# Turning the gathered rows of an expert block by transposing DMA transfers instead of TensorE and VectorE

### What does this kernel compute?

```python
def recurrence(x):                       # x: 8 x 4096 x 1024, f32
    xn = concat(rmsnorm(xl), rmsnorm(xr)) * split_scale
    K = sigmoid(xn @ Wk)
    u, g_in, g_out = split(xn @ Wugg, 3)
    h = scan(K, u * sigmoid(g_in) * (1 - K))
    return (h * sigmoid(g_out)) @ Wout + x

def experts(x):                          # D 1024, DFF 4096, 4 experts, top 2
    p = softmax(x @ Wr + br)
    top, idx = top_k(p, 2)
    h = gelu(einsum('bsd,edf->bsef', x, W1) + b1)
    y = einsum('bsef,efd->bsed', h, W2) + b2
    return sum(take(y, idx) * top / sum(top))

x = x + recurrence(layernorm(x))
x = x + experts(layernorm(x))
```

### Which lines change?

The transposes on TensorE (`transposes2`), the copies on VectorE (`evict_x`) and their semaphores go. ScalarE issues four transposing transfers per block, each turning one tile of 128 rows by 1024 from `xg` to `xT`, after the last gelu of the block before; for the first block, three output tiles before the end of the first stage. TensorE waits for their landing at the start of a block, and GpSimd's next gather waits for it in place of the TensorE transposes.

```diff
 # GpSimd, gather_x(b)
-                    gp.wait_ge(sem["p_x"], 4 * b)
+                    gp.wait_ge(sem["l_xT"], 64 * b)
 # GpSimd, block_rows(b)
                 gp.wait_ge(sem["l_xg"], 64 * min(b + 3, NB))
+                gp.wait_ge(sem["l_xT"], 64 * min(b + 2, NB))
 # VectorE
-            def evict_x(b):
-                base = 4 - 4 * (b % 2) if b > 0 else 0
-                for f in range(4):
-                    dv.wait_ge(sem["p_x"], 4 * b + f + 1)
-                    op(dv.tensor_copy(xT[:, 2 * f:2 * f + 2, :],
-                                      pbb[base + f][:, 0:1024].rearrange("p (k t) -> p k t", k=2)), "v_xT")
...
-                if t == NT - 4:
-                    dv.wait_ge(sem["p_a"], 4 * NU)
-                    evict_x(0)
...
-                if b + 1 < NB:
-                    evict_x(b + 1)
 # ScalarE
+            def transposes2(b):
+                if b == 0:
+                    ac.wait_ge(sem["p_a"], 4 * NU)
+                ac.wait_ge(sem["l_xg"], 64 * (b + 1))
+                for m in range(MT):
+                    ac.dma_start_transpose(out=xT[:, :, m * 128:(m + 1) * 128],
+                                           in_=xg[:, m, :]).then_inc(sem["l_xT"], 16)
             for t in range(NT - LAG, NT):
                 out_rows(t)
+                if t == NT - 3:
+                    transposes2(0)
...
                     ac.activation(h1[:, j, :], pb[base + j % 4][:, 0:512], AF.Gelu,
                                   bias=b1c[:, b % 2, j:j + 1]).then_inc(sem["a_ge"], 1)
+                if b + 1 < NB:
+                    transposes2(b + 1)
 # TensorE
-            def transposes2(b):
-                base = 4 - 4 * (b % 2) if b > 0 else 0
...
-                pe.wait_ge(sem["l_xg"], 64 * (b + 1))
-                for f in range(4):
-                    for k in range(2):
-                        for m in range(MT):
-                            kc = 2 * f + k
-                            i = pe.transpose(pbb[base + f][:, k * 512 + m * 128:k * 512 + (m + 1) * 128],
-                                             xg[:, m, kc * 128:(kc + 1) * 128], idb[:])
-                    i.then_inc(sem["p_x"], 1)
...
-                        if h == 0 and g == (3 if b == 0 else 2) and b + 1 < NB:
-                            pe.wait_ge(sem["a_ge"], JF * (b + 1))
-                            transposes2(b + 1)
                         if h == 1 and g == 0:
                             pe.wait_ge(sem["a_ge"], JF * (b + 1))
-                            if b + 1 < NB:
-                                pe.wait_ge(sem["v_xT"], 4 * (b + 2))
...
-                pe.wait_ge(sem["v_xT"], 4 * (b + 1))
+                pe.wait_ge(sem["l_xT"], 64 * (b + 1))
+                if b == 0:
+                    pe.wait_ge(sem["a_g"], 3 * NU)
+                    pe.wait_ge(sem["v_u"], NU)
```

More of the change, by code:

```diff
@@ L41 @@
         "l_xr0 l_xr1 l_xr2 l_xr3 st_y0 st_y1 st_y2 st_y3 st_h0 st_h1 cv0 cv1 cv2 cv3 st_t0 st_t1 "
-        "l_id0 l_id1 l_b1 l_b2 l_xg l_yg st_sc "
-        "g_iota p_a p_t1 p_o p_pos p_b1 p_x p_1 p_2 p_2p "
[2 rows of a table added]
         "a_own a_g a_f a_r1 a_x1 a_base a_r2 a_hi a_ex a_b1 a_ge "
         "v_own v_set v_x1 v_f v_st v_g8 v_u v_o v_wr v_add v_m2 v_dot v_mx v_mk v_first v_tab v_n v_sched "
-        "v_xT v_b2 v_ev v_y").split() + [f"l_r{i}" for i in range(R)]
+        "v_b2 v_ev v_y").split() + [f"l_r{i}" for i in range(R)]
 LAG = 5
@@ L1164, in positions @@
                 i.then_inc(sem["p_pos"], 1)
-            def transposes2(b):
-                base = 4 - 4 * (b % 2) if b > 0 else 0
-                if b == 0:
-                    pe.wait_ge(sem["a_g"], 3 * NU)
-                    pe.wait_ge(sem["v_u"], NU)
-                pe.wait_ge(sem["l_xg"], 64 * (b + 1))
-                for f in range(4):
-                    for k in range(2):
-                        for m in range(MT):
-                            kc = 2 * f + k
-                            i = pe.transpose(pbb[base + f][:, k * 512 + m * 128:k * 512 + (m + 1) * 128],
-                                             xg[:, m, kc * 128:(kc + 1) * 128], idb[:])
-                    i.then_inc(sem["p_x"], 1)
             pe.wait_ge(sem["v_set"], 9)
@@ L1189, in tensor_program @@
                     out_projection(what[1])
-                    if what[1] == NT - 4:
-                        transposes2(0)
                 elif what[0] == "B":
```

### What does the profiler show before the change?

The page is one execution under the profiler, slowest core; times in us unless marked ns, Lnnn a source line. Parts: engine busy times, 40 slices in busy tenths (PEclk is TensorE's granted clock), DMA queues, the critical chain, the costliest instruction groups (busy, mean ns, idle before and its releaser), DMA issues.

```text
span 3159.7 us, 42208 instructions; the slowest of 8 cores (3084.9 to 3159.7 us)
## 1 busy us (share of the span) xinstructions
PE 3021.6 (96%) x14925; PEld 1423.5 (45%) x15211; DVE 1044.4 (33%) x1850; ACT 970.5 (31%) x1447; POOL 566.9 (18%) x620
## 2 busy tenths in 40 slices
PE   4999999997999996999999999999999999999997
PEld 2444444443444442444444444444544445454443
DVE  6775545553677774201101110110210212121101
ACT  4773222221566663121122122112222123141220
POOL 2001111111022333311102211111221012131110
PEclk9999999998999998999999999999999999999999
DMA  9897999999335459999899766556796468686640
GB/s 172 157 141 118 126 127 129 128 129 130 127 108 132 121 155 229 227 252 217 229 244 218 254 215 207 194 182 212 233 308 224 149 216 316 221 350 191 212 162 28
DMA packets 258100, 591.47 MB, mean 187 GB/s; under 512 B 98377, under 2 KB 176457, under 8 KB 218832
## 3 DMA queue, kind: packets, MB, share of 16 engines
q0 software_dynamic: 184064, 215.19, 39.0%
q1 hardware_dynamic: 73808, 373.34, 36.7%
HBM read 616.20 MB, written 144.92 MB: 241 GB/s over the span
## 4 chain that ended last, share of the span: by engine, by line
PE 88%; DVE 3%; DMA 3%; issue 2%; ACT 2%; another core or an unknown queue 1%; POOL 1%; DVEq 0%; SPq 0%; ACTq 0%; POOLq 0%
PE pb L1244 29%; PE pb L1216 29%; PE pb L1130 24%; PE pb L1146 5%; DMA y_out<-xr 1%; PE pb L1176 1%; DVE bnb L711 1%; ACT h L1082 1%; DMA xr<-x_in 1%; DMA brb<-br 0%; ACT xn L999 0%; DVE hneg L757 0%; DMA sxn<-hi 0%; PE pb L1102 0%
## 5 line engine op out<-in xcount | busy, mean ns | idle before, releaser
L1082 ACT ACTIVATE h<-pb,b1c 128x512 bf16<-128x512 f32 x608 | 407.4, 697 | 1311.0 <-PE pb L1216 1310.8
L1130 PE MATMUL pb<-xnT,wa 128*128 128x512 bf16 x3475 | 777.8, 382 | 31.3 <-DMA wa<-Wugg 19.3
L1130 PEld LDWEIGHTS pb<-xnT,wa 128*128 128x128 bf16 x3552 | 347.6, 98 | 446.8 <-issue 40.0
L926 DVE COPY xT<-pb 128x1024 bf16<-128x1024 bf16 x80 | 55.3, 691 | 1074.3 <-PE pb L1176 1067.0
L1216 PE MATMUL pb<-xT,ring_x 128*128 128x512 bf16 (+1 forms) x1512 | 297.3, 354 | 19.2 <-ACT h L1082 17.8
L1216 PE MATMUL pb<-xT,ring_a 128*128 128x512 bf16 (+1 forms) x1540 | 292.2, 347 | 4.8 <-ACT h L1082 3.3
L1244 PE MATMUL pb<-ring_a,h 128*128 128x512 bf16 x1284 | 284.8, 379 | 1.5
L1244 PE MATMUL pb<-ring_x,h 128*128 128x512 bf16 x1267 | 281.1, 379 | 1.5
L960 DVE SCALAR_TENSOR_TENSOR acc<-pb,tabc,acc 128x512 f32<-128x512 f32 x152 | 114.1, 751 | 453.6 <-PE pb L1244 432.0
L1216 PEld LDWEIGHTS pb<-xT,ring_x 128*128 128x128 bf16 x1536 | 140.6, 98 | 173.5 <-issue 22.1
L1216 PEld LDWEIGHTS pb<-xT,ring_a 128*128 128x128 bf16 x1568 | 142.0, 99 | 153.0 <-issue 3.2
(11 more groups left out here) (187 smaller groups left out, 2750.4 us busy)
## 6 DMA issues: line engine op xcount, KB each, us to landing
ring_x<-sW SPq DMA_DIRECT2D x96, 1024.0 KB, 8.8
ring_a<-sW SPq DMA_DIRECT2D x93, 1024.0 KB, 8.5
sW<-W POOLq DMA_DIRECT2D x64, 1024.0 KB, 32.8
ring_o<-sW SPq DMA_DIRECT2D x46, 1024.0 KB, 7.6
ring_s<-sW SPq DMA_DIRECT2D x23, 1024.0 KB, 8.1
ring_w<-sW SPq DMA_DIRECT2D x23, 1024.0 KB, 9.5
ring_j<-sW SPq DMA_DIRECT2D x23, 1024.0 KB, 8.0
xl<-x_in SPq DMA_DIRECT2D x32, 512.0 KB, 10.2
```

The lines of the kernel that those rows point to most:

```text
L1082: ac.activation(h1[:, j, :], pb[base + j % 4][:, 0:512], AF.Gelu, bias=b1c[:, b % 2, j:j + 1]).then_inc(sem["a_ge"], 1)
L1130: mm = pe.matmul(pb[BANK["P", i, w]][:, 0:512], lhsT=weights(g, c, jj)[:, kc, w, :], rhs=xnT[:, c, kc, :], start=(kc == 0), stop=(kc == KC ...
```

### How fast was the old version?

| | before |
|---|---|
| time, median of 3 runs | 3206.08 us (3142.64 to 3211.34) |
| profiled execution, its own time | 3161.35 us |
| its span, slowest core (core 4) | 3159.7 us |
| spans of the 8 cores | 3084.9 to 3159.7 us |
| TensorE matmul busy | 3021.6 us (96%) |
| VectorE busy | 1044.4 us (33%) |
| ScalarE busy | 970.5 us (31%) |
| granted TensorE clock, per core | 0.986 to 0.992 |
| TensorE's share of the chain that ended last | 88% |

### What did the forecast say?

TensorE was taken to bound the kernel in the expert stage. 36 us gained, less some 15 to 20 us lost to waiting, gave an expected 3175 us, range 3100 to 3420.

### What happened to the run time?

Run time went up by 6.2%.

The changed kernel is slower: the ratio to the kernel before is 1.062, with a 95% interval of 1.053 to 1.070. The executions compared took 3323.8 to 3346.8 us, and 3139.5 and 3142.6 us before.

A forecast was written before the change was run, and what follows sets the result against it.

The forecast's parts named there:

- 36 us of TensorE time saved: Expert stage: removing a burst of 32 transposes, 1.79 us, in each of 20 blocks gains 36 us, all on the path.
- 15 to 20 us lost: Losses set against the gain: 15 us of waiting at the first block, and some for the saturated early blocks.
- VectorE's copies: Expert stage: the removed copies, 55 us in all, give nothing because VectorE is mostly idle there.
- The weight ring: Weight loads in the expert stage: 13 buffers, about 90 us of work, ride out the contention.
- if a transposing transfer of a quarter of that takes as long as a whole plain load, four take 35 us and fit: Before each next block: a plain 1 MB load lands in 8.8 us, so four transfers fit into the half-block.
- about 55 us: Half a block, the time from issuing the transfers to needing their result, from bursts lying 112.3 us apart.
- 15 us allowed for the first block: First block: transfers issued late, three output tiles before its start, so 15 us of waiting there.
- Some for the saturated early blocks: Early blocks, DMA engines 0.95 busy: a further loss without its own figure, within the 15 to 20 us lost.
- The rival that was named: Turning takes 88 us a block, about 33 us waiting in each of 19, about 3800 us; slower by over 2%: 0.40.

### Why was the prediction wrong?

The prediction was about 1% gained, by 36 us of TensorE time saved and 15 to 20 us lost; the kernel became 6% slower. (Taken from the median of 3206 us, its own terms give 3185 to 3190 us and not the 3175 us stated; that decides nothing here.)

What held: the saving. TensorE sets the pace of the expert stage, and a full block undisturbed by waits takes 110.5 us where it took 112.3, the 1.79 us of the transposes. The block gained no more than that, so VectorE's copies gave nothing, as said. The weight ring did ride it out: on the core read, TensorE never waited for weights.

The step that failed: "if a transposing transfer of a quarter of that takes as long as a whole plain load, four take 35 us and fit" into half a block of about 55 us. The four transfers have no one duration. In a quiet block, beside about 2 MB of weight load, they take 14 us, less than half of the estimate, and with the weight loads cut to an eighth 7.3 us; beside heavier traffic they take 42 to 85 us. Contention was asked of the weight loads only, which have a ring to wait in, and not of the transfers, which have one `xT` buffer, cannot start before the last W1 step and are needed at the end of the block.

The main cause of the slower kernel is this contention on the DMA engines: TensorE waits for the transfers. On core 4, the slowest before, the waits came to 105 us before blocks 1 to 4, where GpSimd's transfers that convert the last weights to bf16 run beside the weight loads, and to 99.5 us after three short blocks, where the weight ring is refilled, since a short block uses its 16 pieces in about 32 us: 204 us. With the granted clock lower after each of them (0.95 to 0.98 over the W1 half that follows, in place of 1.00), W1 of six such blocks took 13 us more together (in the seventh TensorE also waited for gelus). 204 + 13 - 36 = 181 us; the core's span grew by 187 us.

How it was shown: without the conversions the transfers of the first blocks landed within 9 us each, the waits there went to zero and the ratio fell from 1.062 to 1.030. With the weight loads cut to an eighth and the conversions kept, a single wait for the transfers, of 3.1 us, was left from 1300 us on, on all eight cores together, and the kernel took 3126 us in its one execution, less than any execution of the kernel before on that chip (3168 us and more). So in the first blocks it takes conversions and weight loads together to make TensorE wait, and later a refill of the ring behind a short block.

How the transfers are held up, the trace shows in part. On core 4 of the changed kernel, the queues of weight loads (q1), conversions and gathers (q0) and transfers (q10), with packets, MB and share of the engines: behind a short block (2380 to 2400 us), before block 2 (1450 to 1470 us) and in a quiet block (1960 to 1968 us).

```profile
q1 hardware_dynamic: 982, 7.18, 95.2%
q10 hardware_dynamic: 982, 0.24, 5.5%
```

```profile
q1 hardware_dynamic: 438, 3.21, 62.0%
q0 software_dynamic: 982, 0.99, 35.3%
q10 hardware_dynamic: 983, 0.24, 12.1%
```

```profile
q10 hardware_dynamic: 3607, 0.90, 67.3%
q1 hardware_dynamic: 148, 1.05, 39.7%
```

In the loaded stretches the transfers moved one packet of 248 bytes for each packet of the queue with the most packets beside them: weight load of 7.3 KB a packet in the first case, GpSimd's queue with 1 KB a packet in the second. A block has 4224 such packets; at 982 in 20 us that is 86 us, as an estimate from these lines, against a half block of 55 us. In the quiet block the loads leave gaps, and 3607 packets go in 8 us. The Trainium skill ("DMA: Bandwidth & Descriptors", section "Queues, rings and completion order") says that each engine takes turns between queues packet by packet; in these stretches the trace agrees. Turns are not all of it: where a wait was left before block 11 although TensorE turned blocks 0 to 4 and those after short ones, 4224 transposing packets went beside 1520 of weight load in 81 us, and each transposing packet held an engine for 115 ns (37.4% of 16 engines) in place of about 24 ns in a quiet block. Why was not isolated.

The second thing missed: "about 55 us" was taken for every block. A short block of one tile has a W2 half of 14 us. But length alone is not it: with TensorE turning the blocks after short ones again, 26 us of waiting turned up one block later, where the time was 55 us and the transfers took 80.

Of the 15 us allowed for the first block nothing showed: TensorE waited 18.0 us for its transfers, and had waited 17.8 us there before, for ScalarE's gelus. "Some for the saturated early blocks" was the term most mis-sized: 105 us. The rival that was named, turning at a tenth of a plain load's rate, 88 us a block in all blocks, happened in part: 42 to 85 us, in seven blocks of 19 on the core read.

Turning blocks 0 to 4 and those after short ones on TensorE again brought the ratio to 1.015 (1.007 to 1.023) and not to the 0.994 expected: one such wait, of 10 to 30 us, remained on each of cores 0 to 3, before block 5 or block 11, and on the others TensorE waited a few us a block for gelus, which a kernel without any transfer shows too. Whether transfers in some blocks only can make the kernel faster was not settled.

### What carries over to other kernels?

A transfer put in place of work on the bounding engine has to be costed in the stretch where it will run, beside the loads of that stretch, and against the time between the release of its buffer and its use; a duration from a quiet stretch says little. Ask it of every kind of block, the shortest above all, and of the block after it, which inherits the refill. A deep ring protects the loads that have it, not the transfer beside them that has one buffer.

### What did the runs show of the hardware?

The issue itself stalls: a transposing transfer took ScalarE 1.25 to 4.3 us to issue in three quiet blocks and up to 29.5 us in loaded ones. In the half block behind the gelus ScalarE had nothing else to do. At the end of the first stage it had other work: there the four issues of the first block held it for 32.4 us (1191.4 to 1223.8 us on core 4), before it went on with the rows that it normalizes.

What the engines move together fell while transfers and conversions ran side by side. On core 4 of the changed kernel, the W1 half, the half block with the wait, and the next W1 half:

```profile
core 4: us, PE busy (x) PEld busy (x) DVE busy (x) ACT busy (x) POOL busy (x), PEclk, DMA share, GB/s
1375.00:1433.00 58.00, 57.49 (x260) 25.79 (x261) 5.14 (x4) 21.77 (x32) 19.28 (x20) 0.97 0.90 241
1433.00:1516.00 83.00, 55.17 (x256) 24.78 (x255) 6.01 (x8) 0.22 (x1) 0.00 (x0) 0.85 1.09 168
1516.00:1573.00 57.00, 57.00 (x260) 25.55 (x259) 5.14 (x4) 21.79 (x32) 19.67 (x20) 0.98 0.89 250
```

The engines are fuller (1.09 by the profile's packet times) and move 168 GB/s in place of 241 to 250. Behind a short block, with weight load instead of conversions, it did not fall: 7.43 MB in 20 us (2380 to 2400 us), 372 GB/s. The Trainium skill ("VectorE: DVE Perf Modes", section "The three transpose paths") gives 1309 ns for a 128x128 tile through a DMA transpose. A block has 32 such tiles, 42 us by that figure as an estimate, one tile after the other; the measured 7.3 us with thin weight loads (0.23 us a tile), 14 us in quiet blocks (0.43) and up to 85 us in loaded ones (2.7) lie on both sides of it, and they decide.
